# A fused attention and FP4 feed-forward pipeline: one product per bank for the softmax shift, one instruction for two tiles' statistics, and new orders of issue

## The chip, the cores and the metric

One core of a Trainium2 chip runs the whole program. The metric is the device time in microseconds of one execution. A core has a matrix engine (PE, with its weight loads shown as PEld), a vector engine (DVE), a scalar engine (ACT), a general engine (POOL) and a queue engine (SP) which here only issues transfers. They run side by side, each its own list of instructions in order, and wait for each other through counting semaphores.

## The reference

The input x has 32 sequences of 256 rows of 128 numbers. Four layers follow each other, each of the form x + f(layernorm(x)):

```python
x = x + attn_a(_layernorm(x), wq, wk, wv, wo, ...)   # 16 heads of 8, causal window of 32
x = x + ffn(_layernorm(x), w_gate, w_up, w_down)     # FP4 blocks of 16, inner width 352
x = x + attn_b(_layernorm(x), W_Q, W_K, W_V)         # one head of 128, causal
x = x + ffn(_layernorm(x), w_gate, w_up, w_down)
```

A layernorm subtracts the mean of a row and divides by sqrt(variance + 1e-5). In attn_a, q and k get an RMS norm of each head, then `softmax(scores)` over at most 32 allowed keys, then the product with v and the output projection. The feed-forward layer rounds its input and its hidden values to FP4 with a scale per block of 16.

## The kernel before

**Turns.** Each of the 32 sequences is two tiles of 128 rows. The kernel is a software pipeline written out by hand: turn t runs from -1 to 37, and in one turn every engine does each stage once, each for another sequence. The stages are A1 (layernorm, q, k, v), A2 (scores, softmax, values, projection), F 0 (first feed-forward), B (second attention) and F 1 (second feed-forward); their distances in turns are LAG_A1 = 0, LAG_A2 = 1, LAG_F = (2, 4) and LAG_B = 3. In the lists, `T1` and `T2` stand for one and two turns later, so `T2` work belongs to the older sequence. The order of the work on each engine is the order of the lines in its function `turn(T)`: POOL's from L467, ACT's from L662, DVE's from L1002, PE's from L1328, SP's from L327. No planner runs in the kernel. An engine whose next line waits holds back all that stands below it.

**Softmax shift.** `scores` (PE) adds a mask and the products of q and k into two banks `ps_s`, each of 128 rows by 8 windows of 64 columns. `smax` (L819, DVE) takes the negated maximum of each window: 16 numbers per row and tile, into `mx`. `smax_part1` (L826) rounds them to bf16 (`mx1`), `smax_part2` (L830) stores the rest (`mx2`). `shift` (PE) adds both parts to each bank, by two products of the identity with the part broadcast over the 64 columns: 4 products of 512 columns for each tile, 8 in a turn. `exp` (L558, ACT) then reads the shifted bank, with no bias of its own.

```python
for m in (mx1, mx2):
    z = mm(ps_s[b][:], identb[:], m[:, i, 8 * b:8 * b + 8].unsqueeze(2).to_broadcast([P, 8, WIN]),
           False, m is mx2)
```

**Statistics.** `stats` (DVE) runs four times in a turn, once for each layernorm. It issues one `bn_stats` (L719) for each of the two tiles, waits for them, and issues one `bn_aggr` (L723) for each, which joins the even and odd halves to mean and variance. `rstd` (POOL, L401 to L406) adds the epsilon, negates the mean, raises to the power -0.5 and multiplies: four small instructions. `normed` (L586, ACT) then scales the rows, one instruction per tile.

**Other names the change touches.** `x_max`, `x_scales`, `x_inverse`, `x_up`, `x_round` and `h_max`, `h_scales`, `h_inverse`, `h_up`, `h_round` are DVE's part of the FP4 rounding; `x_scaled`, `x_quantised`, `h_scaled`, `h_quantised` are POOL's; `x_lift`, `h_lift` (L568, L563) are ACT's. `o_sums`, `o_normed`, `o_bad_found`, `o_guarded` (L977 to L993, DVE) divide the attention's output by its sums. `values` (PE) multiplies the probabilities by v's windows, which SP's `place_v` copies into `v_win` by 16 transfers. `probs_transpose` and `probs_t_evac` share the bank `ps_pt`.

## Time and profile before

| | us |
|---|---|
| median of 3 runs | 912.27 |
| lowest and highest of them | 910.91, 916.04 |
| the profiled execution's own time | 909.51 |
| its span, first to last instruction | 907.7 |
| PE busy | 799.0 (88%) |
| DVE busy | 789.6 (87%) |
| ACT busy | 629.4 (69%) |
| POOL busy | 516.7 (57%) |

The span is that of the profiled execution; its own time holds 1.8 us around it. The busy time of an engine is the time in which at least one of its instructions runs. Matmuls are pipelined and their ends modelled, so PE counts as busy for a short tail behind each run of products. TensorE's granted clock was 0.97 of full speed over the span. A turn in the full stretch can be read off by the first product of `values`, which comes once in each.

### The profile page before, as it was taken

The page shows a single profiled execution, that of the slowest core. Times are in us where ns is not written, and L with a number is a line of the kernel's source. Part 1 is how long each engine was busy: PE and PEld are TensorE (multiplying, and loading weights), DVE is VectorE, ACT ScalarE, POOL GpSimd, SP SyncE. Part 2 cuts the span into 40 slices and gives each one's busy share as a digit, 9 for nine tenths or more (in the row PEclk, how much of TensorE's full clock was granted, in tenths as well). Part 3 has the DMA queues.
Part 4 walks back from the last instruction along what each step waited for, and adds up shares of the span by engine and source line. Part 5 has one row for each costly group of instructions (what it writes and reads, how often), then busy time and mean ns, then how long its engine had stood idle before and what let it go on. Part 6 is the DMA issues. An engine that isn't in the chain of part 4 may idle for free.

```text
span 907.7 us, 31202 instructions
## 1 busy us (share of the span) xinstructions
PE 799.0 (88%) x11121; PEld 574.9 (63%) x11121; DVE 789.6 (87%) x2486; ACT 629.4 (69%) x1484; POOL 516.7 (57%) x922
## 2 busy tenths in 40 slices
PE   3778999998999999999999999999999999997764
PEld 1445666666676766666666666666666676665542
DVE  5667899998999999999999999999999999997742
ACT  2546777777777777777777777777777777765431
POOL 4234465665666656666665665666666665654421
PEclk9989999999999999999999999999999999998875
DMA  2000000000011111000001111000001110000000
GB/s 65 20 18 18 19 18 20 13 21 22 22 25 24 26 24 25 12 23 22 22 24 25 25 25 25 16 19 24 22 22 25 25 25 19 14 16 22 7 6 12
DMA packets 59290, 19.36 MB, mean 21 GB/s; under 512 B 40896, under 2 KB 59136, under 8 KB 59136
## 3 DMA queue, kind: packets, MB, share of 16 engines
q1 hardware_dynamic: 58560, 17.10, 8.0%
q8 instruction: 90, 1.47, 0.7%
q14 instruction: 64, 0.52, 0.2%
q10 hardware_dynamic: 576, 0.26, 0.1%
HBM read 5.27 MB, written 4.19 MB: 10 GB/s over the span
## 4 chain that ended last, share of the span: by engine, by line
PE 52%; DVE 18%; issue 14%; POOL 4%; ACT 0%; POOLq 0%; DVEq 0%; ACTq 0%
PE ps_s L1079 10%; PE ps_m L1079 8%; PE ps_g L1079 8%; PE ps_x L1079 6%; PE ps_pt L1181 6%; PE ps_u L1079 5%; PE ps_a L1079 4%; DVE mx L819 4%; PE ps_x L1239 3%; DVE f_hu L742 2%; DVE f_bn L719 1%; DVE y_in L971 1%; PE ps_u L1232 1%; DVE o_n L993 1%; DVE o_n L982 1%
## 5 line engine op out<-in xcount | busy, mean ns | idle before, releaser
L445 POOL TENSOR_TENSOR f_hs<-f_h,h_inv 128x704 f32<-128x704 f32 x64 | 88.8, 1388 | 113.9 <-DVE h_inv L907 113.9
L453 POOL TENSOR_TENSOR f_hq<-f_hr,h_short 128x352 f32<-128x352 f32 x128 | 102.7, 812 | 51.2 <-DVE f_hr L745 51.0
L1079 PEld LDWEIGHTS ps_x<-wd_t,f_ht 128*128 128x128 f32 x768 | 105.8, 201 | 27.6 <-issue 12.4
L1079 PE MATMUL ps_x<-wd_t,f_ht 128*128 128x128 f32 x768 | 116.4, 290 | 4.1 <-ACT f_ht L497 4.1
L1079 PE MATMUL ps_g<-wgu_t,f_xt 128*128 128x352 f32 x256 | 102.7, 483 | 2.5 <-ACT f_xt L497 0.9
L428 POOL TENSOR_TENSOR f_xs<-f_xn,x_inv 128x256 f32<-128x256 f32 x64 | 54.8, 856 | 82.4 <-DVE x_inv L891 82.4
L1079 PE MATMUL ps_u<-wgu_t,f_xt 128*128 128x352 f32 x256 | 98.2, 465 | 0.1
L1239 PE MATMUL ps_x<-ident,f_hq 128*128 128x128 f32 x384 | 68.7, 290 | 33.2 <-POOL f_hq L453 14.1
L819 DVE TENSOR_REDUCE mx<-ps_s 128x8 f32<-128x512 f32 x128 | 82.4, 686 | 12.2 <-PE ps_s L1079 12.1
L563 ACT ACTIVATE f_hlift<-f_hs 128x704 bf16<-128x704 f32 x64 | 50.6, 791 | 55.4 <-POOL f_hs L445 55.4
L497 ACT ACTIVATE probs_t<-ps_pt 128x512 f32<-128x512 f32 x128 | 76.3, 596 | 13.3 <-PE ps_pt L1181 13.3
L437 POOL TENSOR_TENSOR f_xq<-f_xr,x_short 128x256 f32<-128x256 f32 x64 | 39.9, 623 | 77.5 <-DVE f_xr L745 77.5
L1239 PEld LDWEIGHTS ps_x<-ident,f_hq 128*128 128x128 f32 x384 | 45.6, 146 | 59.6 <-issue 41.6
L1181 PE MATMUL ps_pt<-ident,probs 128*128 128x128 f32 x512 | 79.1, 277 | 1.6 <-ACT probs_t L497 1.2
L1079 PE MATMUL ps_s<-k_st,q_t 32*32 32x256 f32 x2048 | 80.5, 382 | 0.0
L933 DVE SCALAR_TENSOR_TENSOR f_g<-f_tanh,ps_g 128x352 f32<-128x352 f32 x128 | 66.4, 519 | 14.4 <-ACT f_tanh L553 11.4
L497 ACT ACTIVATE f_ht<-ps_x 128x384 f32<-128x384 f32 x128 | 62.2, 486 | 23.7 <-PE ps_x L1239 21.0
L1079 PE MATMUL ps_s<-mx,identb 128*128 128x512 bf16 x256 | 72.0, 384 | 5.4 <-DVE mx L830 1.8
L558 ACT ACTIVATE probs<-ps_s 128x512 f32<-128x512 f32 x128 | 72.9, 596 | 1.1 <-PE ps_s L1079 0.8
L941 DVE TENSOR_TENSOR f_h<-f_g,ps_u 128x352 f32<-128x352 f32 x128 | 66.2, 517 | 6.8 <-PE ps_u L1079 0.7
L1181 PEld LDWEIGHTS ps_pt<-ident,probs 128*128 128x128 f32 x512 | 56.8, 141 | 20.3 <-issue 13.2
L553 ACT ACTIVATE f_tanh<-ps_g 128x352 f32<-128x352 f32 x128 | 58.8, 460 | 9.2 <-PE ps_g L1079 8.9
(164 smaller groups left out, 2087.0 us busy)
## 6 DMA issues: line engine op xcount, KB each, us to landing
v_win<-v_s SPq DMA_DIRECT2D x448, 16.0 KB, 1.8
x_ln<-in_L_attn_a_x_dram SPq DMA_DIRECT2D x32, 128.0 KB, 2.3
out_dram<-y_out SPq DMA_DIRECT2D x32, 128.0 KB, 2.1
v_win<-v_s SPq DMA_DIRECT2D x64, 8.0 KB, 1.8
ffn_raw<-in_L_ffn_w_down_dram SPq DMA_DIRECT2D x1, 176.0 KB, 2.6
ffn_raw<-in_L_ffn_w_gate_dram SPq DMA_DIRECT2D x2, 64.0 KB, 3.1
ffn_raw<-in_L_ffn_w_up_dram SPq DMA_DIRECT2D x2, 64.0 KB, 2.5
w_raw<-in_L_attn_a_wq_w_dram ACTq DMA_DIRECT2D x1, 64.0 KB, 2.1
```

Source lines behind the costliest of these rows:

```text
L428: pool.tensor_tensor(f_xs[:, c].rearrange("p i (b k) -> p (i b) k", k=FP4_BLOCK), f_xn[:, c].rearrange("p i (b k) -> p (i b) k", k=FP4_BLOCK),
L445: pool.tensor_tensor(f_hs[:, c].rearrange("p (b k) -> p b k", k=FP4_BLOCK), f_h[:, c].rearrange("p i (b k) -> p (i b) k", k=FP4_BLOCK), h_ ...
L453: pool.tensor_tensor(f_hq[:, c, i, 0:FF].rearrange("p (b k) -> p b k", k=FP4_BLOCK), f_hr[:, c, i * FF:i * FF + FF].rearrange("p (b k) -> ...
L497: return act.activation(out, in_, ACT.Copy)
L553: act.activation(f_tanh[:, c, i], ps_g[:, 0:FF], ACT.Tanh).then_inc(done[f"f_tanh_{c}"], 1)
L558: act.activation(probs[:, i, b], ps_s[b][:], ACT.Exp).then_inc(done["p"], 1)
L819: dve.tensor_reduce(mx[:, i, b * 8:b * 8 + 8], ps_s[b][:].rearrange("p (a c) -> p a c", c=WIN), AX, ALU.max, negate=True).then_inc(done["m ...
L933: dve.scalar_tensor_tensor(f_g[:, c, i], f_tanh[:, c, i], 1.0, ps_g[:, 0:FF], ALU.add, ALU.mult).then_inc(done[f"f_g_{c}"], 1)
L941: dve.tensor_tensor(f_h[:, c, i], f_g[:, c, i], ps_u[:, 0:FF], ALU.mult).then_inc(done[f"f_h_{c}"], 1)
L1079: return pe.matmul(out, lhsT, rhs, start=start, stop=stop, skip_group_check=True)
L1181: z = pe.transpose(ps_pt[:, a * P:a * P + P], probs[:, i, r, a * P:a * P + P], ident[:])
L1239: z = pe.transpose(ps_x[:, k * P:k * P + P], f_hq[:, c, i, k * P:k * P + P], ident[:])
```

## The change

The shift: `smax_part1` and `smax_part2` write both bf16 parts side by side into `mx_parts`, 32 columns for each bank, of which 16 are used. `mx_transpose` (PE) transposes the 64 columns of a tile into the bank `ps_pt`, `mx_transposed` (ACT) copies them to `mx_t`, and `shift` multiplies 16 rows of `mx_t` by 16 rows of a constant 0-and-1 selection `mx_sel` for each bank: 2 products of 512 columns for each tile. `selection` (POOL) makes `mx_sel` once. `probs_transpose` of a tile's first half now waits for `mx_t`. The statistics: one `bn_stats` reads both tiles interleaved, so that its even half is tile 0 and its odd half tile 1; `bn_aggr` is gone, and POOL's first instruction divides by 128 and adds the epsilon. All five lists have new orders; the boundary of a turn is at another place of the cycle in them.

```diff
-        a_bn = sb("a_bn", [P, TILES, 6])
-        a_mv = sb("a_mv", [P, TILES, 2])
+        a_bn = sb("a_bn", [P, TILES, 3])
...
-        mx1 = sb("mx1", [P, TILES, G * NJ], BF16)
-        mx2 = sb("mx2", [P, TILES, G * NJ], BF16)
+        mx_parts = sb("mx_parts", [P, TILES, 2, QD], BF16)
+        mx_t = sb("mx_t", [2 * QD, TILES, P], BF16)
+        mx_sel = sb("mx_sel", [2 * QD, 512], BF16)
...
+            def selection(T):
+                if T.seq(LAG_A1):
+                    return
+                pool.memset(mx_sel[:], 0.0).then_inc(sel_made, 1)
+                for n, m in enumerate((0, 1, 4, 5)):
+                    pool.wait_ge(sel_made, 1 + n)
+                    pool.affine_select(out=mx_sel[:], in_=mx_sel[:], compare_op=ALU.not_equal, fill=1.0, base=-8 * m,
+                                       pattern=[[-1, 8], [0, WIN]], channel_multiplier=1).then_inc(sel_made, 1)
...
-                pool.tensor_tensor(ve, mv[:, :, 1], ln_eps[:], ALU.add).then_inc(done[s.format("ve")], 1)
-                pool.tensor_tensor(nm, ln_zero[:], mv[:, :, 0], ALU.subtract)
+                pool.tensor_scalar(ve, bn[:, :, 2], 1.0 / D, LN_EPS, ALU.mult, ALU.add).then_inc(done[s.format("ve")], 1)
+                pool.tensor_tensor(nm, ln_zero[:], bn[:, :, 1], ALU.subtract)
...
+            def mx_transposed(T, i):
+                T.wait(done["mx_t_ps"], LAG_A2, TILES, i + 1)
+                T.wait(done["s_shift"], LAG_A2 + 1, 2 * TILES, 2 * i + 2)
+                copy(mx_t[:, i], ps_pt[0:2 * QD, 0:P]).then_inc(done["mx_t"], 1)
...
-                for i in range(TILES):
-                    z = dve.bn_stats(bn[:, i], x[:, i])
-                z.then_inc(done[vec], 1)
-                T.wait(done[vec], lag, len(steps), steps.index("stats") + 1)
-                for i in range(TILES):
-                    z = dve.bn_aggr(mv[:, i], bn[:, i])
-                z.then_inc(done[s.format("aggr")], 1)
+                dve.bn_stats(bn.rearrange("p i k -> p (i k)"), x.rearrange("p i d -> p d i")).then_inc(done[s.format("stats")], 1)
...
-                dve.tensor_copy(mx1[:, i], mx[:, i]).then_inc(done["mx1"], 1)
+                dve.tensor_copy(mx_parts[:, i, :, 0:8], maxima(i)).then_inc(done["mx1"], 1)
...
-                dve.tensor_tensor(mx2[:, i], mx[:, i], mx1[:, i], ALU.subtract).then_inc(done["mx2"], 1)
+                dve.tensor_tensor(mx_parts[:, i, :, 8:16], maxima(i), mx_parts[:, i, :, 0:8], ALU.subtract
+                                  ).then_inc(done["mx2"], 1)
...
-            def shift(T, i, b):
+            def mx_transpose(T, i):
 
                 T.wait(done["mx2"], LAG_A2, TILES, i + 1)
-                for m in (mx1, mx2):
-                    z = mm(ps_s[b][:], identb[:], m[:, i, 8 * b:8 * b + 8].unsqueeze(2).to_broadcast([P, 8, WIN]),
-                           False, m is mx2)
-                z.then_inc(done["s_shift"], 1)
+                if i:
+                    T.wait(done["pt"], LAG_A2, 2 * TILES, 2 * i)
+                else:
+                    T.wait(done["pt"], LAG_A2 + 1, 2 * TILES)
+                mm(ps_pt[0:2 * QD, 0:P], mx_parts[:, i].rearrange("p b a -> p (b a)"), identb[:]).then_inc(done["mx_t_ps"], 1)
+
+            def shift(T, i):
+
+                T.wait(done["mx_t"], LAG_A2, TILES, i + 1)
+                if i == 0 and T.seq(LAG_A2) == 0:
+                    pe.wait_ge(sel_made, 5)
+                for b in range(2):
+                    rows = slice(QD * b, QD * b + 16)
+                    mm(ps_s[b][:], mx_t[rows, i], mx_sel[rows], False, True).then_inc(done["s_shift"], 1)
```

The new order on each engine, starting where DVE takes up `o_sums` (PE: `values`) so that it can be laid beside the old one. Names after a slash are of the older sequence (`T2`), numbers are (stage, tile) as in the code:

```
DVE  o_sums/ o_normed/ o_bad_found/ h/(1,1) o_guarded/ h_max/1 b_sums/ h_scales/1 h_inverse/1 b_residual/
     a_residual/ f_stats0 f_stats1 smax(0,0) smax(0,1) f_residual/(0,0) smax_part1(0) smax_part2(0) h_up/1
     x_max0 x_scales0 x_inverse0 h_round/1 qk_clip f_residual/(0,1) b_stats x_up0 x_round0 x_max1 ms_sum
     smax(1,0) x_scales1 smax(1,1) x_inverse1 smax_part1(1) ms_eps smax_part2(1) seed f_residual/(1,0)
     gate(0,0) root_a h(0,0) x_up1 root_b x_round1 root_c gate(0,1) h(0,1) root_y h_max0 root_a h_scales0
     root_b f_residual/(1,1) h_inverse0 root_y a_stats gate(1,0) b_max h(1,0) h_up0 gate(1,1) h_round0
PE   values/ x4 up/(1,1) b_p_transpose/ qk_transpose b_values/ o_transpose/ h_transpose/(0,0) a_project/
     scores(0,0) scores(0,1) v/ down/(0,0) a_x_transpose mx_transpose(0) h_transpose/(0,1) shift(0) qk
     down/(0,1) probs_transpose(0,0) scores(1,0) h_transpose/(1,0) scores(1,1) probs_transpose(0,1)
     x_transpose0 down/(1,0) gate(0,0) up(0,0) mx_transpose(1) h_transpose/(1,1) gate(0,1) up(0,1)
     b_x_transpose shift(1) down/(1,1) x_transpose1 b_left_and_v gate(1,0) probs_transpose(1,0) b_scores
     up(1,0) gate(1,1) probs_transpose(1,1)
ACT  k_stacked o_transposed/ q_transposed h_t/(0,0) a_normed h_lift/1 v_evac/ f_normed0 a_x_transposed
     mx_transposed(0) h_t/(0,1) exp(0,0) exp(0,1) f_normed1 x_lift0 probs_t_evac(0,0) squares h_t/(1,0)
     x_t0 probs_t_evac(0,1) tanh(0,0) mx_transposed(1) x_lift1 b_normed tanh(0,1) h_t/(1,1) b_x_transposed
     exp(1,0) x_t1 exp(1,1) b_tv_evac tanh(1,0) probs_t_evac(1,0) h_lift0 tanh(1,1) probs_t_evac(1,1)
     b_exp b_p_transposed
POOL h_quantised/(0,0) x_biased a_rstd_nb h_quantised/(0,1) h_scaled/1 f_rstd_nb0 f_rstd_nb1 x_scaled0
     h_quantised/(1,0) x_quantised0 h_quantised/(1,1) b_rstd_nb x_scaled1 x_quantised1 h_scaled0 qk_normed
SP   store, load_x, place_v (before: load_x, place_v, store, of other sequences)
```

In the old orders `h_round/0` stood between `o_bad_found` and `o_guarded`, `h_up/1` between `smax_part1(0)` and `smax_part2(0)`, `f_stats1` behind `h_round/1`, and `a_residual` ahead of `b_residual`, which came after `f_stats0`. On POOL `a_rstd_nb` and `x_biased` came ahead of both `h_quantised/0`, and `f_rstd_nb1` behind `x_quantised0`. On ACT `f_normed1` stood behind `h_t/(1,0)`, and `a_normed` ahead of `h_t/(0,0)` as the last line of the turn.

## Rows read from the trace of the kernel before

**Rows 1.** Windows: fill, full stretch and drain; busy us of PE, PEld, DVE, ACT, POOL.
```profile
0.00:110.74 110.74, 78.48 (x1080) 49.66 (x1083) 73.92 (x231) 58.21 (x134) 43.77 (x96) 0.95 0.12 29
110.74:824.00 713.26, 668.60 (x9714) 487.58 (x9714) 670.77 (x2138) 543.16 (x1285) 444.33 (x778) 1.00 0.09 22
824.00:907.70 83.70, 51.94 (x340) 37.65 (x339) 44.91 (x119) 28.01 (x67) 28.57 (x49) 0.73 0.03 7
```

**Rows 2.** Timeline of PE over one turn: start, us, engine, line, operation, [idle before].
```profile
442.47 1.40 PE L1079 MATMUL ps_a<-v_win,probs_t 128*32 128x18 f32 x128
...
446.27 0.44 PE L1317 MATMUL ps_a<-ident,o_n 128*128 128x128 f32 x2 [0.90 <-DVE o_n L993]
...
452.31 1.04 PE L1079 MATMUL ps_s<-mx,identb 128*128 128x512 bf16 x4
...
454.81 0.30 PE L1079 MATMUL ps_s<-win_mask,identb 32*32 32x256 bf16 x8
454.93 0.61 PE L1079 MATMUL ps_s<-k_st,q_t 32*32 32x256 f32 x16
455.47 0.66 PE L1181 MATMUL ps_pt<-ident,probs 128*128 128x128 f32 x4
...
467.86 1.40 PE L1079 MATMUL ps_a<-v_win,probs_t 128*32 128x18 f32 x128
```

**Rows 3.** Timeline of DVE over the same turn.
```profile
442.20 0.88 DVE L742 SCALAR_TENSOR_TENSOR f_hu<-f_hlift,f_hs 128x704 f32<-128x704 bf16 x1
...
443.92 0.36 DVE L977 RECIPROCAL o_rs<-ps_a 128x32 f32<-128x32 f32 x1 [0.32 <-PE ps_a L1079]
...
444.98 0.89 DVE L745 SCALAR_TENSOR_TENSOR f_hr<-f_hlift,f_hu 128x704 f32<-128x704 bf16 x1
445.78 0.44 DVE L993 COPY_PREDICATED o_n<-o_bad,zeros 128x256 f32<-128x256 uint8 x1
...
448.55 0.49 DVE L719 BATCH_NORM_STATS2 f_bn<-y_in 128x6 f32<-128x128 f32 x2
...
449.23 0.58 DVE L971 SCALAR_TENSOR_TENSOR y_in<-ps_m,b_rs,y_mid 128x128 f32<-128x128 f32 x2
...
451.29 0.88 DVE L742 SCALAR_TENSOR_TENSOR f_hu<-f_hlift,f_hs 128x704 f32<-128x704 bf16 x1
...
464.72 0.42 DVE L907 RECIPROCAL h_inv<-h_short 128x44 f32<-128x44 f32 x1
...
467.59 0.88 DVE L742 SCALAR_TENSOR_TENSOR f_hu<-f_hlift,f_hs 128x704 f32<-128x704 bf16 x1
```

**Rows 4.** Groups of instructions of DVE by line, whole span.
```profile
L879 DVE TENSOR_REDUCE x_amax<-f_xn 128x16 f32<-128x256 f32 x64 | 26.5, 414 | 8.8 <-ACT f_xn L586 8.8
```

**Rows 5.** Groups of instructions of PE by line, whole span.
```profile
L1079 PE MATMUL ps_s<-mx,identb 128*128 128x512 bf16 x256 | 72.0, 384 | 5.4 <-DVE mx L830 1.8
```

**Rows 6.** Timeline of ACT over the same turn.
```profile
451.31 0.87 ACT L586 ACTIVATE f_xn<-y_in,f_nb,f_rstd 128x128 f32<-128x128 f32 x2
452.21 0.39 ACT L497 ACTIVATE a_xt<-ps_m 127x256 f32<-127x256 f32 x1
```

**Rows 7.** Groups of instructions of ACT by line, whole span.
```profile
L521 ACT ACTIVATE wqk_b<-ps_x 128x128 f32<-128x128 f32 x1 | 0.3, 278 | 1.3 <-PE ps_x L1079 1.3
```

**Rows 8.** Timeline of POOL over the same turn.
```profile
442.21 0.93 POOL L401 TENSOR_TENSOR a_ve<-a_mv,ln_eps 128x2 f32<-128x2 f32 x1
...
444.16 0.73 POOL L423 TENSOR_TENSOR x_ln<-x_ln,bias 128x256 f32<-128x256 f32 x1
445.94 1.65 POOL L453 TENSOR_TENSOR f_hq<-f_hr,h_short 128x352 f32<-128x352 f32 x2 [1.05 <-DVE f_hr L745]
448.31 1.39 POOL L445 TENSOR_TENSOR f_hs<-f_h,h_inv 128x704 f32<-128x704 f32 x1 [0.72 <-DVE h_inv L907]
...
450.74 0.20 POOL L406 TENSOR_TENSOR f_nb<-f_nm,f_rstd 128x2 f32<-128x2 f32 x1
```

**Rows 9.** Timeline of SP's queue, last copy into the window tile.
```profile
462.07 0.59 SPq L320 DMA_DIRECT2D v_win<-v_s  x1
```

258 lines of the change are left out of this document (130 added, 128 removed).

## The prediction

> **What bounds the kernel now.** I read the busy shares first. In the full stretch, from `values` of the fourth sequence to `values` of the last, there are 28 turns in 713.3 us, so 25.47 us a turn [rows 1]. PE is busy for 668.6 / 28 = 23.9 us of it and DVE for 670.8 / 28 = 24.0 us: both within 6% of full, while ACT has 19.4 us and POOL 15.9 us [rows 1]. A change that helps only one of the two would be caught by the other; this one takes work from both.
>
> Then I followed the chain of one turn in PE's and DVE's timelines, with time 0 where `values` starts, 442.47 [rows 2]. PE is a solid run of work until `values` ends. Then DVE leads: `o_sums` starts at 1.45, and from there through the guarded output, the hidden maxima, the residuals, the statistics, `smax` and its two parts DVE hardly stops until PE's `shift` starts at 9.84 [rows 2, 3]. PE has other work meanwhile, but waits for DVE, 0.90 us at `o_transpose` alone [rows 2]. From the shift PE is solid again up to the next `values` at 25.39, which is 15.55 us [rows 2]. So the turn has two parts: **A**, 9.84 us, set by `values` and a DVE chain, and **B**, 15.55 us, set by PE. The reader should see that a saving counts in A only on that chain, and in B only if PE does it.
>
> **The statistics.** One layernorm now takes DVE from 448.55 to 449.23, 0.68 us for four instructions [rows 3]. The new single one reads 256 numbers per partition. No row shows it on interleaved tiles. Bounds: a reduction of 256 numbers runs 0.41 us [rows 4], and in an unbroken list each instruction overlaps its follower by about 0.08 (0.88 or 0.89 long, next one 0.80 later [rows 3]), so 0.34 us at best; if the interleaved reading were no better than the four it replaces, 0.68. I take 0.34: a pair of the old ones runs 0.49 [rows 3], so some 0.28 each, and 128 numbers more make that 0.41, as in the reduction. That is 0.34 saved four times, 1.36 us of DVE a turn, of 24.0. Where the time is saved matters: in A one `stats` is halved but `f_stats1` is moved in, 0.68 becomes 0.34 + 0.34, no change.
>
> **DVE's new order.** Two long instructions leave A's chain: `h_round/0` (444.98 to 445.78, 0.80 us) and `h_up/1`, of the same size, which stood ahead of `smax_part2` [rows 3]. Nothing else of size enters. So `smax_part2` ends 1.6 us earlier after `values`, at about 8.2 in place of 9.8.
>
> **The shift.** Four products of 512 columns take 1.04 us and one alone 0.38 [rows 2, 5], so each further one costs (1.04 - 0.38) / 3 = 0.22. Eight become four: PE loses 0.87 us a turn. Added are two transposes of 128 columns, by the same rate 0.055 each, 0.11 in all. Net 0.76 us of PE a turn, or 0.8 of it in B if A's pair is counted as part of the block that starts at the shift. But the first shift gets a longer way: after part 2, the transpose (0.2 us to its end, an estimate), ACT's copy of 64 x 128, for which rows give 0.28 (128 x 128) and 0.39 (127 x 256) [rows 6, 7], I take 0.3, and two hand-overs of 0.05. That is 0.6 us, and `h_transpose/(0,1)`, 0.33 us that PE had to do anyway, covers half of it.
>
> **The queue that the copy stands in.** ACT does `f_normed0` (0.87) and `a_x_transposed` (0.39) before the copy [rows 6]. `f_normed0` waits for POOL: now `h_scaled/1` starts at 5.84 in this frame and the last small instruction ends at 8.47, 2.63 later [rows 8]. In the new order `h_scaled/1` stands behind the two halves of `h_quantised/0` (1.65), `x_biased` (0.73) and `a_rstd_nb`. The last takes 1.95 now, 442.21 to 444.16, because its first instruction is 0.93 long where small ones take 0.20; that one lies exactly under DVE's `h_up/0`, 442.20 to 443.08 [rows 3, 8], and in the new order only instructions that are not of this form run on DVE at that time. So I take 1.95 - 0.73 = 1.2 and 3.6 us in all from 1.45 on; `h_scaled/1` starts near 5.1, its values being ready near 5.0. Then `f_rstd_nb0` ends at 7.7, `f_normed0` at 8.6, `a_x_transposed` at 8.95, the copy at 9.25. The shift starts at about 9.35 in place of 9.84. So the copy is late by this queue rather than by the maxima.
>
> **Row groups.** A product with 16 rows uses one row group of the array. The 24 products of `scores` take 454.81 to 455.47, 0.66 us [rows 2]; at 0.11 for 256 columns they would take 2.6 in line. That is four at a time, the number of column groups, although the two banks also use two row groups. So I let the two shift products of a tile run one behind the other, 0.43 us. The Trainium skill (TensorEngine Tiling (Array Packing), Key Properties) says that different tiles can run in parallel; by that the pair would take 0.22 and the turn would lose 0.43 us more. The same section says that a change of tiling mode drains TensorE, which speaks against this change; the 0.66 us is just three rounds of 0.22, and shows no such drain around `scores`.
>
> **Costed at nothing.** POOL's `tensor_scalar` in place of a sum: 0.20 us as its small neighbours have now [rows 8]. The copies on ACT, 0.6 us a turn, lie in its 6 us of idle time. SP's new order: the last copy of v is issued at 462.07 and `values` starts 5.8 us later [rows 2, 9]; a turn shorter by 1.4 leaves room. `selection` runs once, in the fill. One stall is new: `h_up0` now comes 2.87 us after `h_inverse0` starts, over a path through `h_scaled` (1.39) and the lift [rows 3, 8]; with `a_stats` between them shortened by 0.34, DVE waits for up to 0.3 there. It stays outside the sum as long as DVE has slack: 24.0 - 1.36 = 22.6 us of work.
>
> **The sum.** A: 9.35. B: 15.55 - 0.87 + 0.055 = 14.7. A turn of 24.1 us, 1.4 less, and DVE with 22.6 us of work fits. Over 28 turns: -39 us. Fill and drain, 110.7 and 83.7 us [rows 1], run at part load; each layernorm on the way is 0.34 shorter and the last fill turns shrink like the others, against the longer way of the shift: -3 us (0 to -8). Total -42, from 909.5 of the profiled execution to 867.5. The median of the runs stands 2.8 above that execution, so I predict 870.
>
> **Rivals.**
> 1. *Waits vanish too.* If the new orders also spare the small waits, DVE sets the turn: 22.6 + 0.8 = 23.4. 2.0 x 28 + 3 = 59 less: 853. For it: every list is rewritten. Against it: the queue ahead of the copy. Chance 0.12.
> 2. *Row groups overlap.* 0.43 us less in a turn, 12 us beyond the forecast: 858. Against it speak the 24 products in 0.66 us. Chance 0.08. This is what the Trainium skill's page named above would give.
> 3. *The queue decides.* If `a_ve` keeps its 0.93 us [rows 8] at its new place ahead of `h_scaled/1`, all that hangs on it slips 0.7: shift at 10.1, turn 24.8, 0.67 x 28 + 3 = 22 less: 890. Chance 0.17. If it slips 1.4, nothing is left but noise: 912, chance 0.05.
> 4. *Slower: the interleaved statistics are slow.* The place is `bn_stats` on DVE, four times a turn. Up to about 0.5 us DVE's slack hides it; from 0.68 on DVE has more work than before. At 1.0 us DVE has 24.0 + 4 x 0.32 = 25.3 us of work, and with the 1.5 us idle that it has now a turn of 26.8: 948. For it: no row shows this form. Against it: the old form is no slower per number than the reduction of 256 [rows 3, 4]. Chance 0.08.
>
> **How the numbers follow.** The forecast, a turn of 23.7 to 24.5 us, has chance 0.50 and its own range 858 to 884. Rivals 1 and 2 lie below, 845 to 860. The range of 8 in 10 takes them in with most of rival 3: 848 to 900. What a measurement of this kernel can tell from no change is about 0.5%, 4.6 us. Faster by more: 0.50 + 0.12 + 0.08 + 0.16 = 0.86. Within: 0.06. Slower: 0.08.
>
> **What would show it.** One `bn_stats` of about 0.41 us; `o_sums` to the end of `smax_part2` 6.7 us in place of 8.3; the first shift pair starting about 9.35 after `values`; ACT's copy coming right behind `a_x_transposed`, with `mx_transpose` long done; `values` every 24.1 us. The prediction is wrong if `bn_stats` runs over 0.6 us, if the copy waits for `f_normed0` past 9.7, or if DVE's idle time stays at 1.5 us a turn while its work falls, which would mean that it, not PE's block B, sets the turn.

## The result and the profile after

The median went from 911.8 us (19 runs) to 908.2 us (19 runs), a ratio of 0.9944 with a 95% interval of 0.9928 to 0.9960. The change makes the kernel faster by half a per cent; the forecast was 870 with a range of 848 to 900, and the time lies outside it. The profiled execution took 908.84 us with a span of 907.0.

Busy time of the three stretches, cut at `values` of the fourth and behind `values` of the last turn, as in [rows 1]:

```profile
core 0: us, PE busy (x) PEld busy (x) DVE busy (x) ACT busy (x) POOL busy (x), PEclk, DMA share, GB/s
0.00:121.08 121.08, 87.38 (x1065) 54.55 (x1065) 71.37 (x196) 60.01 (x142) 45.38 (x98) 0.90 0.11 27
121.08:824.21 703.13, 669.96 (x9655) 477.54 (x9654) 643.50 (x1808) 551.97 (x1341) 440.94 (x779) 1.00 0.09 22
824.21:907.00 82.79, 51.45 (x340) 35.85 (x339) 43.41 (x101) 28.05 (x67) 30.18 (x49) 0.74 0.02 7
```

Three readings. The fill is 10.4 us longer than before (`values` of the fourth sequence at 121.08 in place of 110.67). The 28 full turns are 10.2 us shorter, 25.11 us each on average in place of 25.475, and the drain 0.9. And PE's busy time per turn has not changed: 669.96 / 28 = 23.93 against 23.9, though 0.76 us of products were to leave it; DVE's fell from 24.0 to 23.0.

The turn from `values` at 297.01 to that at 321.89, 24.88 us, is the commonest; the commonest one before was 25.39. PE's timeline of its part A, as in [rows 2]:

```profile
297.01 1.39 PE L1091 MATMUL ps_a<-v_win,probs_t 128*32 128x18 f32 x128
298.33 0.86 PE L1091 MATMUL ps_u<-wgu_t,f_xt 128*128 128x352 f32 x2
...
300.87 0.38 PE L1339 MATMUL ps_a<-ident,o_n 128*128 128x128 f32 x2
301.09 0.49 PE L1261 MATMUL ps_x<-ident,f_hq 128*128 128x128 f32 x3
301.89 0.71 PE L1091 MATMUL ps_a<-wo_t,o_t 128*128 128x128 f32 x4 [0.31 <-ACT o_t L503]
...
303.42 0.30 PE L1091 MATMUL ps_s<-win_mask,identb 32*32 32x256 bf16 x8 [0.15 <-PE ps_s L1091]
...
306.14 0.24 PE L1091 MATMUL ps_pt<-identb,mx_parts 128*64 128x128 bf16 x1 [0.37 <-DVE mx_parts L841]
306.31 0.55 PE L1261 MATMUL ps_x<-ident,f_hq 128*128 128x128 f32 x3
306.79 0.39 PE L1091 MATMUL ps_s<-mx_sel,mx_t 16*128 16x512 bf16 x2
307.11 1.13 PE L1091 MATMUL ps_m<-wqk_t,a_xt 128*128 128x256 f32 x4
```

DVE's timeline in the same stretch, as in [rows 3]:

```profile
303.10 0.77 DVE L731 BATCH_NORM_STATS2 f_bn<-y_in 128x6 f32<-128x256 f32 x2
304.28 1.29 DVE L827 TENSOR_REDUCE mx<-ps_s 128x8 f32<-128x512 f32 x2 [0.41 <-PE ps_s L1091]
...
305.91 0.18 DVE L841 TENSOR_TENSOR mx_parts<-mx,mx_parts 128x16 bf16<-128x16 f32 x1
```

and ACT's, as in [rows 6]:

```profile
300.00 1.57 ACT L623 ACTIVATE k_st<-ps_g,k_mask 128x256 f32<-128x256 f32 x4
301.44 0.40 ACT L503 ACTIVATE o_t<-ps_a 128x256 f32<-128x256 f32 x1
...
305.91 0.36 ACT L503 ACTIVATE a_xt<-ps_m 127x256 f32<-127x256 f32 x1
306.42 0.27 ACT L503 ACTIVATE mx_t<-ps_pt 64x128 bf16<-64x128 f32 x1
```

Of the kernel before, three lines beside those in [rows 2, 3] matter now. PE's timeline had a second wait, and the product behind the four transposes at 455.47 came late:

```profile
451.44 0.52 PE L1239 MATMUL ps_x<-ident,f_hq 128*128 128x128 f32 x3 [0.45 <-DVE y_mid L952]
...
456.06 0.30 PE L1079 MATMUL ps_s<-win_mask,identb 32*32 32x256 bf16 x8
```

and DVE's had `smax` starting where `b_residual` (449.23, 0.58 long) ended:

```profile
449.81 1.29 DVE L819 TENSOR_REDUCE mx<-ps_s 128x8 f32<-128x512 f32 x2
```

PE's waits at `o_transpose` (0.90 [rows 2]) and at `h_transpose` (0.45) are gone. Three others stand in their place, 0.31 for ACT's copy `o_t`, which stands behind the four key copies, 0.15, and 0.37 for the maxima. A is 9.78 long (9.84 before), B 15.10 (15.55 before). DVE itself now waits 0.41 ahead of `smax`, for PE's `scores`. `smax_part2` ends 9.08 after `values` (305.91 and 0.18 on DVE) where it had ended at 9.79 (452.09 and 0.17), and the first shift starts 0.70 behind that in place of 0.05.

To see where PE's 0.76 us went, I took from PE's timelines the slot of every group of products, from its start to the start of the next one, less the wait printed at that one, and summed by kind over one common turn:

```
us in a turn                        before (442.47)   after (297.01)
shift                                 1.74 (x8)         0.64 (x4)      -1.10
transpose of the maxima                -                0.34 (x2)      +0.34
h_transpose, x12                      1.40              1.96           +0.56
up, x8                                2.38              2.66           +0.28
qk_transpose, x4                      0.49              0.74           +0.25
qk, x4                                0.86              0.97           +0.11
b_p_, o_, a_x_, probs_transpose       3.49              2.95           -0.54
all others                           13.68             13.79           +0.11
work / waits / turn            24.04 / 1.35 / 25.39   24.05 / 0.83 / 24.88
```

So the shift saved more than forecast (1.10 against 0.87), and the slots of products that are the same as before took it back. They must be read with care, for three things are mixed in them. First, a wait shorter than 0.15 us isn't printed and stays in the slot of the group ahead. The 0.74 of `qk_transpose` is one: four such products take 0.44 elsewhere (318.86), and the weights of `b_values` behind them had to wait for ACT's copy `b_pt`, as PE's weight loads show:

```profile
300.10 0.74 PEld L1091 LDWEIGHTS ps_m<-b_tv,b_pt 128*128 128x128 f32 x6 [0.38 <-ACT b_pt L503]
```

Second, a group ahead of a printed wait is counted to the modelled end of its last product, 0.16 more than when its successor follows at once (`h_transpose` 0.49 at 301.09, 0.33 at 447.85), and the change has three printed waits where there were two. Third, some successors do come later beside a product of another tile size, as `qk` does (0.97). So the 24.05 holds waiting too, and the 0.83 understates it.

### The profile page after: what moved, and what is told of

The parts are those of the page before. It is cut to its first block, busy times and chain, and to the rows that moved or that the text cites. A ratio compares the mean times of both kernels' runs of the same rounds, so it can differ in the third digit from the quotient of the medians.

```text
span 907.0 us, 30890 instructions
## 1 busy us (share of the span) xinstructions
PE 808.8 (89%) x11057; PEld 567.9 (63%) x11057; DVE 758.3 (84%) x2103; ACT 640.0 (71%) x1548; POOL 516.5 (57%) x926
## 4 chain that ended last, share of the span: by engine, by line
PE 69%; issue 12%; DVE 8%; ACT 5%; POOL 5%; POOLq 0%; ACTq 0%; DVEq 0%
PE ps_s L1091 12%; PE ps_m L1091 9%; PE ps_u L1091 8%; PE ps_g L1091 8%; PE ps_x L1091 7%; PE ps_a L1091 7%; PE ps_pt L1203 6%; PE ps_x L1261 5%; DVE mx L827 4%; ACT k_st L623 3%; PE ps_g L1148 2%; PE ps_u L1254 1%; ACT o_t L503 1%; PE ps_pt L1091 1%; POOL f_hs L450 1%
## 5 line engine op out<-in xcount | busy, mean ns | idle before, releaser
L458 POOL TENSOR_TENSOR f_hq<-f_hr,h_short 128x352 f32<-128x352 f32 x128 | 100.8, 789 | 78.5 <-DVE f_hr L752 78.3
L1091 PEld LDWEIGHTS ps_x<-wd_t,f_ht 128*128 128x128 f32 x768 | 103.6, 201 | 18.3 <-ACT f_ht L503 16.8
L1091 PE MATMUL ps_u<-wgu_t,f_xt 128*128 128x352 f32 x256 | 103.0, 484 | 1.1 <-issue 0.8
L827 DVE TENSOR_REDUCE mx<-ps_s 128x8 f32<-128x512 f32 x128 | 84.5, 684 | 21.7 <-PE ps_s L1091 21.7
L1261 PE MATMUL ps_x<-ident,f_hq 128*128 128x128 f32 x384 | 71.2, 296 | 18.1 <-POOL f_hq L458 15.2
L1203 PE MATMUL ps_pt<-ident,probs 128*128 128x128 f32 x512 | 81.6, 283 | 2.9 <-ACT probs_t L503 1.6
L1203 PEld LDWEIGHTS ps_pt<-ident,probs 128*128 128x128 f32 x512 | 62.0, 145 | 34.1 <-issue 24.5
L1091 PE MATMUL ps_s<-k_st,q_t 32*32 32x256 f32 x2048 | 82.6, 392 | 0.0
L1261 PEld LDWEIGHTS ps_x<-ident,f_hq 128*128 128x128 f32 x384 | 43.2, 146 | 36.3 <-POOL f_hq L458 28.0
L749 DVE SCALAR_TENSOR_TENSOR f_hu<-f_hlift,f_hs 128x704 f32<-128x704 bf16 x64 | 56.7, 886 | 7.5 <-ACT f_hlift L574 7.5
```

The costliest lines, as they stand in the source:

```text
L458: pool.tensor_tensor(f_hq[:, c, i, 0:FF].rearrange("p (b k) -> p b k", k=FP4_BLOCK), f_hr[:, c, i * FF:i * FF + FF].rearrange("p (b k) -> ...
L749: return dve.scalar_tensor_tensor(out, lift, FP4_HALVES, xs, ALU.max, ALU.add)
L827: dve.tensor_reduce(mx[:, i, b * 8:b * 8 + 8], ps_s[b][:].rearrange("p (a c) -> p a c", c=WIN), AX, ALU.max, negate=True).then_inc(done["m ...
L1091: return pe.matmul(out, lhsT, rhs, start=start, stop=stop, skip_group_check=True)
L1203: z = pe.transpose(ps_pt[:, a * P:a * P + P], probs[:, i, r, a * P:a * P + P], ident[:])
L1261: z = pe.transpose(ps_x[:, k * P:k * P + P], f_hq[:, c, i, k * P:k * P + P], ident[:])
```

## The experiments

"Turn" is the commonest one of the full stretch, A and B its parts, "start" is `values` of the fourth sequence, all from the profiled execution of each kernel. Each ratio is to runs of the kernel before on the same chip.

```
kernel                       ratio  95% interval      median   A      B     turn    mean   start
before                       1.000                     911.8  9.84  15.55  25.39  25.475  110.67
the change                   0.9944 0.9928 to 0.9960   908.2  9.78  15.10  24.88  25.11   121.08
new statistics alone         1.0024 1.0007 to 1.0041   913.8  9.84  15.54  25.38  25.41   113.74
new shift alone              1.0267 1.0237 to 1.0297   936.2 10.51  15.21  25.72  26.00   123.47
new orders alone             1.0152 1.0127 to 1.0176   925.2  9.38  16.34  25.72  25.92   113.60
new orders and statistics    0.9993 0.9974 to 1.0012   912.0  9.28  15.88  25.16  25.43   115.79
SP's old order               0.9969 0.9952 to 0.9987   909.4  9.78  15.10  24.88  25.11   121.05
padded transpose and shift * 0.9893 0.9873 to 0.9914   902.3  9.72  15.06  24.78  24.98   117.86
padded transpose             0.9931 0.9907 to 0.9954   906.8  9.73  15.09  24.82  25.13   117.90
key copies split             0.9916 0.9892 to 0.9940   904.8  9.65  15.10  24.75  25.04   119.22
idle products in the fill    0.9932 0.9907 to 0.9958   905.7  9.78  15.10  24.88  25.09   117.48
all three *                  0.9805 0.9780 to 0.9831   895.7  9.60  15.05  24.65  24.88   113.13
 same, old shift             0.9910 0.9890 to 0.9931   904.6  9.16  15.88  25.04  25.31   111.66
 same, old statistics *      0.9987 0.9965 to 1.0010   910.1  9.68  15.48  25.16  25.40   117.98
```

In the traces of the kernels with the padded shift, those marked * and `gate_inside` below, one product of each pair of shifts has no record: they hold 64 such products and 128 weight loads for them, where the changed kernel has 128 of both. A printed shift there is the second of its pair, so A is counted from one product of 0.22 before it.

### The change in its parts

The new statistics in the old orders; the new shift in the old orders, its transpose and copy put close ahead of it; all five new orders with the old shift, with and without the new statistics.

```diff
 # stats_alone: before, and
-                for i in range(TILES):
-                    z = dve.bn_stats(bn[:, i], x[:, i])
...
+                dve.bn_stats(bn.rearrange("p i k -> p (i k)"), x.rearrange("p i d -> p d i")).then_inc(done[s.format("stats")], 1)
 # shift_alone: before, with mx_parts, mx_transpose, mx_transposed and shift of the change
 # orders_stats: the change, and
-                if T1.on(LAG_A2): mx_transpose(T1, 0)
-                if T1.on(LAG_A2): shift(T1, 0)
+                if T1.on(LAG_A2): shift(T1, 0, 0)
+                if T1.on(LAG_A2): shift(T1, 0, 1)
 # orders_alone: the same, with the old bn_stats and bn_aggr on semaphores of their own
```

> The kernel before with the merged statistics alone, in the old orders. Theory 1 (a saving counts only on the chain that sets the turn, and PE's block from the shift to the next values is as long as before): of the 1.36 us that DVE saves in a turn, only the 0.34 of f_stats0, which lies on the chain to the shift, shortens the turn. Turn 25.05 to 25.15 in place of 25.4, some 8 to 10 us less in all, 0.989 to 0.991 of before. Rival (DVE's whole work sets the turn): 1.3 us a turn, 36 us less, 0.96. Second rival (nothing, since PE is the bound): 1.00.

> The kernel before with the new shift alone: transposes where the shift products stood, the first pair of products behind one feed-forward transpose, the second where its last products stood. Theory 1 (each small product makes the next full product about 0.15 us later, and the first shift comes 0.6 us later through the transpose and ACT's copy): what PE saves goes there, a turn of 25.3 to 25.6, ratio 0.997 to 1.008. Rival (the terms of the forecast: PE loses 0.76 us of work and the way to the first shift costs 0.3 net): a turn of 24.9, ratio 0.985.

> The changed kernel with the old shift put back: four products of 512 columns for a tile, no transpose and no copy, everything else new. Theory 1: the first shift starts 0.6 us earlier after values, the block behind it is 0.45 us longer, so the turn is 24.7 to 24.9 against 24.9 of the changed kernel, ratio to before 0.985 to 0.995; the new shift is worth nothing. Rival (the new shift saves PE 0.76 us a turn): this kernel is 15 to 20 us slower than the changed one, ratio 1.01 to 1.015. If the slow start of the changed kernel comes from the new shift, its values of the first sequence start near 37 us again and not at 42; if from the new orders, near 42.

> The changed kernel with the old shift and the old statistics: the new orders alone (the old statistics are counted on semaphores of their own). Theory 1: the chain to smax is now set by PE's scores, with 0.4 to 0.6 us of slack on DVE, of which the two statistics ahead of smax take 0.68: a turn of 24.9 to 25.1, ratio 0.990 to 1.000. Rival (DVE's work decides): 1.3 us a turn more than with the new statistics, ratio above 1.02.

Alone, no part helps: 1.0024, 1.0267 and 1.0152. Only together do they come below 1. The new statistics in the old lists leave the turn at 25.38: DVE has 0.34 us less to do there, and spends part of it waiting for `scores` (its timeline in that kernel):

```profile
450.02 0.43 DVE L713 BATCH_NORM_STATS2 f_bn<-y_in 128x6 f32<-128x256 f32 x1
450.52 0.61 DVE L960 SCALAR_TENSOR_TENSOR y_in<-ps_m,b_rs,y_mid 128x128 f32<-128x128 f32 x2
451.28 1.29 DVE L808 TENSOR_REDUCE mx<-ps_s 128x8 f32<-128x512 f32 x2
```

DVE's timeline shows `smax` 0.15 behind the end of the instruction ahead of it, where before it followed without a gap. The new shift alone lengthens A by 0.67, since the transpose and ACT's copy come on top of a chain that nothing shortened, and shortens B by 0.34 only. In the new orders it costs A 0.50 (9.28 to 9.78) and saves B 0.78 (15.88 to 15.10). The new orders with the statistics give back 0.56 in A and cost 0.33 in B.

PE's timeline of `orders_stats` shows what B paid for:

```profile
309.87 0.83 PE L1068 MATMUL ps_g<-wgu_t,f_xt 128*128 128x352 f32 x2
...
311.90 0.83 PE L1068 MATMUL ps_g<-wgu_t,f_xt 128*128 128x352 f32 x2 [0.24 <-DVE f_g L922]
```

These are `gate(0,0)` and `gate(0,1)`, which write the same bank. The second waits until ACT's `tanh` and DVE's `gate` of the first have read it, 28 times in that trace and 8.4 us in all. The two stand 2.02 to 2.03 us apart here, in the change (312.46 and 314.49) and in `all_three` (302.25 and 304.27) alike. In the kernel before they were 2.39 apart, with `down/(1,0)` and a shift between them, and nothing waited. The new list of PE has less work between the two than that round trip lasts, so B isn't set by PE alone, and what is saved between them, the gain of the padded second transpose for one, saves nothing. No run moves the two gates apart again, so what that would give isn't shown.

### What sets A

```diff
 # h_round_first: before, and
+                if T2.on(LAG_F[0]): h_round(T2, 0)
                 if T2.on(LAG_A2): o_sums(T2)
                 if T2.on(LAG_A2): o_normed(T2)
                 if T2.on(LAG_A2): o_bad_found(T2)
-                if T2.on(LAG_F[0]): h_round(T2, 0)
                 if T2.on(LAG_A2): o_guarded(T2)
 # h_round_later: before, and
-                if T2.on(LAG_F[0]): h_round(T2, 0)
                 if T2.on(LAG_A2): o_guarded(T2)
+                if T2.on(LAG_F[0]): h_round(T2, 0)
 # stats_h_later: h_round_later with the new statistics
 # split_k: the change, ACT's list
-                if T1.on(LAG_A2): k_stacked(T1)
+                if T1.on(LAG_A2): k_stacked(T1, range(H4 - 1))
                 if T2.on(LAG_A2): o_transposed(T2)
+                if T1.on(LAG_A2): k_stacked(T1, [H4 - 1])
```

> Kernel before, with only DVE's h_round(0) of the older sequence moved ahead of o_sums to behind h_scales/1, that is 0.80 us later in its list (after o_guarded). Theory (A, the stretch from values to the first shift, is set in the kernel before by o_sums, o_guarded, PE's o_transpose, ACT's copy, the projection and scores): o_guarded comes 0.8 sooner, PE's wait of 0.90 at o_transpose goes, scores start up to 0.8 sooner, A falls from 9.84 towards 9.1 to 9.3 and the turn to 24.7 to 24.9; 28 turns give 14 to 20 us, 893 to 898, ratio 0.982. Rival 1 (my prediction's: the whole DVE chain up to smax_part2 sets A): h_round stays on that chain, only later, so the turn stays at 25.39, ratio 1.000. Rival 2 (PE has no slack: what is not waited at o_transpose is waited elsewhere, at h_transpose for h_round, which is now later, or by ACT's copies of the keys): turn 25.3 to 25.6, ratio 0.998 to 1.008, with PE's wait moved to h_transpose.

The kernel that ran under this name moved `h_round` ahead of `o_sums`, not behind `o_guarded` as its expectation says; it tests the opposite. It took 960.2 us, ratio 1.0497 (1.0459 to 1.0535). In PE's timeline:

```profile
503.61 0.44 PE L1317 MATMUL ps_a<-ident,o_n 128*128 128x128 f32 x2 [1.64 <-DVE o_n L993]
...
505.65 1.49 PE L1079 MATMUL ps_m<-b_tv,b_pt 128*128 128x128 f32 x6
...
508.26 1.65 PE L1079 MATMUL ps_x<-wd_t,f_ht 128*128 128x128 f32 x6
```

The wait at `o_transpose` grows from 0.90 to 1.64, and in this turn products then run at half speed for 7 us (`b_values` 1.49 where one turn earlier it took 0.83): the busy time by stretch gives a granted clock of 0.61 of 2.4 GHz over 8.2 us, so most of it is spent at 1.2.

```profile
core 0: us, PE busy (x) PEld busy (x) DVE busy (x) ACT busy (x) POOL busy (x), PEclk, DMA share, GB/s
478.00:503.00 25.00, 23.35 (x345) 17.09 (x332) 23.94 (x76) 19.41 (x46) 15.85 (x28) 1.00 0.10 23
503.60:511.80 8.20, 8.19 (x79) 6.22 (x80) 6.06 (x18) 3.81 (x9) 2.53 (x5) 0.61 0.00 1
```

Turns of 26.1 us, at the full clock, come between turns of 27.7 to 28.5 in which it falls, 13 of 28. So 0.74 us more waiting costs 1.6 us a turn (27.06 on average), 0.7 as the wait itself and the rest through the clock. In the full stretch of the kernel before, with 0.90 there, the granted clock was 1.00 throughout [rows 1]. The wait is 1.64 in the turns at full clock too, so what decides in which it falls isn't shown.

> Kernel before, with only DVE's h_round(0) of the older sequence moved from ahead of o_guarded to right behind it. Everything from h(1,1) on keeps its place in DVE's list; o_guarded ends 0.8 us sooner. (An earlier run had it moved ahead of o_sums instead, the other way, though its expectation described this move.) Theory 1 (the DVE chain from o_sums to smax_part2 sets A, as predicted): PE's wait of 0.90 at o_transpose goes, but the maxima come no sooner, PE waits elsewhere, the turn stays within 0.05 of 25.39, ratio 0.998 to 1.002. Theory 2 (PE's chain through o_transpose and scores sets A, with DVE slack behind it): scores start 0.3 sooner, when ACT's fourth key copy ends, and the turn falls to 25.1, ratio 0.991. Rival (h_quantised starts 0.4 later and h_transpose waits for it): turn 25.5 to 25.8, ratio 1.005 to 1.015.

> Kernel before with the new statistics and with h_round(0) right behind o_guarded, the lists otherwise as before. The statistics alone gave 1.0024 and a turn of 25.38, with DVE waiting 0.3 for scores instead. Theory (A had two chains of equal length, DVE's and that of o_guarded, o_transpose and scores, so only a cut in both shows): A falls by 0.3, the turn to 25.05 to 25.1, ratio 0.990 to 0.993. Rival (a third chain, the key copies or POOL's queue ahead of ACT's f_normed, is as long): the turn stays at 25.3 to 25.4, ratio 1.000.

`h_round_later` took 915.6 us, ratio 1.0031 (1.0015 to 1.0047), turn 25.50; `stats_h_later` 911.0 us, 0.9979 (0.9957 to 1.0001), turn 25.23. The first shows why the large wait was worth nothing. PE's timeline in it:

```profile
447.66 0.44 PE L1317 MATMUL ps_a<-ident,o_n 128*128 128x128 f32 x2 [0.22 <-DVE o_n L993]
448.54 0.30 PE L1079 MATMUL ps_s<-win_mask,identb 32*32 32x256 bf16 x8 [0.44 <-ACT k_st L612]
...
453.61 0.52 PE L1239 MATMUL ps_x<-ident,f_hq 128*128 128x128 f32 x3 [0.71 <-DVE y_mid L952]
```

0.90 has become 0.22 at the same place, 0.44 for the last key copy, and `h_transpose` waits 0.71 for `y_mid` in place of 0.45: the sum is the same, and `y_mid` is a step of DVE's list behind `smax`. With the new statistics on top, A falls to 9.68, 0.16 less, and the 0.45 for `y_mid` stays. Within a few tenths, three chains end at the first shift in the kernel before: DVE's list, the guarded output through `scores`, and ACT's key copies.

> The changed kernel with the copy of the attention's transposed output put ahead of the last of the four key copies on ACT. Theory: the way from values to the first shift is set by the key copies, the output's copy, the projection, the scores and the maxima, so 0.25 to 0.3 us on ACT is 0.25 us of a turn: 24.6 to 24.65, 7 us less. Rival: DVE's own list to smax sets it, 0.4 us behind at most; nothing below 0.1 us a turn.

In the changed kernel the key copies hold `o_t` back. With the fourth behind it, no wait is printed there any more, A falls by 0.13, the turn to 24.75, and the whole to 904.8 us, though the intervals of the two ratios still overlap.

### What the small products cost

```diff
 # pad_transpose: the change, and
-        mx_parts = sb("mx_parts", [P, TILES, 2, QD], BF16)
+        mx_parts = sb("mx_parts", [P, TILES, 4, QD], BF16)
...
-                mm(ps_pt[0:2 * QD, 0:P], mx_parts[:, i].rearrange("p b a -> p (b a)"), identb[:]).then_inc(done["mx_t_ps"], 1)
+                mm(ps_pt[:, 0:P], mx_parts[:, i].rearrange("p b a -> p (b a)"), identb[:]).then_inc(done["mx_t_ps"], 1)
 # pad_all: that, with mx_sel of 128 rows by 2 banks, and
-                    mm(ps_s[b][:], mx_t[rows, i], mx_sel[rows], False, True).then_inc(done["s_shift"], 1)
+                    mm(ps_s[b][:], mx_t[:, i], mx_sel[:, b], False, True).then_inc(done["s_shift"], 1)
```

> The changed kernel with the new shift on the full array: the transpose takes 128 columns of weights (the upper 64 zero), the shift products take 128 rows (all others zero). Theory: what follows a small product is late because its weights can't be loaded under it; then h_transpose behind the transpose falls from 0.50 to about 0.35 us, the pair of shift products rises from 0.32 to 0.43, the product behind it falls by 0.1: net 0.1 to 0.3 us less a turn, 3 to 8 us. Rival: small products cost nothing to their neighbours and two of them overlap: 0.2 us more a turn, 6 us more than the changed kernel.

> Changed kernel, with only the transpose of the maxima padded from 64 to 128 columns (the copy on ACT then has 128 rows in place of 64); the shift keeps its 16 rows per bank. What is computed is the same. Theory (a product that uses only part of the array costs its neighbours time, the transpose as well as the shift; but the two shift products of 16 rows partly overlap, 0.32 us apart in place of 0.43): the product behind the transpose starts about 0.15 sooner, twice a turn, and the overlap is kept, so a turn of 24.6 to 24.7 in place of 24.87 and 901 to 903 us, ratio to before 0.988, as good as with both padded (0.989). Rival 1 (only the shift's rows cost, through the qk products behind it): the turn stays at 24.87, ratio 0.994. Rival 2 (all of it comes from the transpose): turn 24.5, below the version with both padded, ratio 0.984.

Padding with zeros makes the array do more arithmetic and, with both padded, the kernel faster: 902.3 us. With the transpose alone it is 906.8, which the intervals don't tell from the change, where I had expected the two to be equal. With both padded the span fell by 6.9 us (907.0 to 900.1), of which 3.2 were gained before the fourth `values`, and 0.10 a turn behind it. Weight loads of the changed kernel (PEld, the second transpose of a turn):

```profile
312.83 0.49 PEld L1091 LDWEIGHTS ps_u<-wgu_t,f_xt 128*128 128x128 f32 x2
313.81 0.11 PEld L1091 LDWEIGHTS ps_pt<-identb,mx_parts 128*64 128x64 bf16 x1 [0.49 <-issue]
313.98 0.31 PEld L1261 LDWEIGHTS ps_x<-ident,f_hq 128*128 128x128 f32 x3
```

and those of the padded one (`all_three`), at the same place:

```profile
302.62 0.49 PEld L1093 LDWEIGHTS ps_u<-wgu_t,f_xt 128*128 128x128 f32 x2
303.21 0.10 PEld L1093 LDWEIGHTS ps_pt<-identb,mx_parts 128*128 128x128 bf16 x1
303.50 0.31 PEld L1266 LDWEIGHTS ps_x<-ident,f_hq 128*128 128x128 f32 x3 [0.20 <-issue]
```

The 128 x 64 load waits until the product ahead of it is through (0.49 of idle loader) and stands at the start of its own product, 313.81; the 128 x 128 load runs 0.29 ahead of its product at 303.50. The transpose's slot is 0.17 in the first case and 0.06 in the second, as I had forecast for it (0.10 for the first transpose of a turn, 295.96 to 296.06). The same is seen around `scores`, whose tiles are 32 x 32: in the kernel before, the four transposes at 455.47, which stand between two groups of `scores`, have their successor 0.59 later, where four elsewhere take 0.44. In the changed kernel four that only follow `scores` take 0.49 (311.08) and four that only stand ahead of them 0.53 (308.74). The Trainium skill (TensorEngine Tiling (Array Packing), Key Properties) says that a change of tiling mode drains TensorE; the trace agrees, in that the load of another tile size doesn't start before the product ahead is through. By the same page different tiles can run in parallel, and that is true as well: the two 16-row products last 0.39 together (306.79), one alone 0.38, and two in line 0.59 (459.92 in the kernel before). But their successor starts 0.32 after the first, not 0.22, and the `qk` products behind them take 0.97 in place of 0.86, so that the overlap has gained nothing.

### The old shift and the old statistics, once the rest is mended

```diff
 # all_three: the change with pad_all, split_k and warm
 # split_warm_old_shift: the same with the old shift, as in orders_stats
 # three_old_stats: all_three with two bn_stats and two bn_aggr
```

> Changed kernel with three edits together: transpose and shift both padded to the whole array, the transposed attention output copied on ACT ahead of the fourth key copy, and 21 idle products in the fill (they write a bank that is overwritten later; nothing else is left out). Alone they gave 0.9893, 0.9916 and 0.9932 where the change gives 0.9944. Theory (they lie in different places: B, A and the fill): the savings add up, 5.9 + 3.4 + 2.5 = 11.8 us below 908.2, so 896.4, ratio 0.983; turn 24.6. Rival (padding and the sooner scores end on the same wait, DVE's maxima or ACT's copy of them): only the larger counts, 900 us, ratio 0.987.

> The version with three edits (its ratio 0.9805, 895.7 us), but with the old shift: 8 products of the identity with the broadcast maxima's parts in place of transposes, copies and 4 products; new statistics, new orders, split key copies and the 21 idle products of the fill stay. Theory (the new shift saves PE 1.3 us of products a turn less 0.16 for the transposes and 0.3 of neighbours and one longer way, so some 0.5 us a turn net): turn 25.1 to 25.2, 28 turns x 0.5 = 14 us more, 908 to 910 us, ratio 0.995. Rival (the new shift is worth nothing, the gain of that version comes from its other edits): 895 to 899 us, ratio 0.981 to 0.985.

> The version with three edits (0.9805), with the old statistics: per layernorm two bn_stats and two bn_aggr, counted on semaphores of their own, at the places of the new order. DVE gets 1.36 us of work a turn back, 0.68 of it ahead of the maxima. Theory (in the new order DVE waits 0.45 for scores there, and both lists are nearly full, so 0.34 to 0.68 in A is more than that slack, less than its whole): A 0.2 to 0.4 longer and a turn of 25.0 to 25.3, ratio 0.992 to 1.000. Rival (the statistics are worth nothing, as in the kernel before alone): turn 24.65 to 24.75, ratio 0.981 to 0.984.

All three edits together give 895.7 us, 12.5 below the change and 17 below the kernel before. Against the same version with the old shift, 904.6, the turn is 0.39 shorter, half of the 0.76 forecast. The parts tell why: B falls by 0.83 (15.88 to 15.05), and A grows by 0.44 (9.16 to 9.60). PE's timeline of `all_three` at the first shift, and the weight loads of its two products:

```profile
295.96 0.23 PE L1093 MATMUL ps_pt<-identb,mx_parts 128*128 128x128 bf16 x1 [0.37 <-DVE mx_parts L843]
...
296.79 0.38 PE L1093 MATMUL ps_s<-mx_sel,mx_t 128*128 128x512 bf16 x1 [0.21 <-issue]
```

```profile
296.55 0.11 PEld L1093 LDWEIGHTS ps_s<-mx_sel,mx_t 128*128 128x128 bf16 x2 [0.22 <-ACT mx_t L503]
```

The 0.21 is not idle time but the first of the two products, whose record is missing. The loads wait 0.22 for ACT's copy of the transposed maxima, the transpose 0.37 for the maxima.

The old statistics in this version cost 14.4 us (910.1), 0.51 in the turn; by the ratios, which compare runs on the same chip, 1.9%. What was worth nothing in the old lists is worth 1.6 to 1.9% in the new ones.

### The fill

```diff
 # warm: the change, PE's list; the result goes to a bank that is written again before it is read
                 if T1.on(LAG_A1): qk(T1)
+                if T1.on(LAG_A1) and T1.seq(LAG_A1) == 0: warm(14)
...
                 if T1.on(LAG_A2): qk_transpose(T1)
+                if T1.on(LAG_A2) and T1.seq(LAG_A2) == 0: warm(7)
```

> The changed kernel with 14 idle products of 512 columns behind the first qk and 7 behind the first transposes of q and k, into a bank that nobody reads before it is rewritten. Theory: the changed kernel starts 10.5 us later into the full stretch because PE's granted clock rises to 2.4 GHz only near 62 us (products of the feed-forward layer take 1.54 and 0.96 there), where before it rose near 26; with the idle products it rises before 20 us, values of the fourth sequence come 6 to 10 us earlier, ratio to before 0.984 to 0.989. Rival: the late start is the order of the work, the clock does not matter in a stretch in which PE mostly waits; 0 to 1 us.

The fourth sequence reaches `values` 10.4 us later than before. New orders alone take 2.9 of it, with the statistics 5.1, the shift the other 5.3 (115.79 to 121.08). One cause is the clock. PE's timeline of the kernel before had

```profile
25.23 1.78 PE L1079 MATMUL ps_s<-mx,identb 128*128 128x512 bf16 x4
26.85 1.03 PE L1079 MATMUL ps_m<-wqk_t,a_xt 128*128 128x256 f32 x4
```

and that of the changed kernel

```profile
26.45 0.60 PE L1091 MATMUL ps_s<-mx_sel,mx_t 16*128 16x512 bf16 x2 [0.45 <-ACT mx_t L503]
26.99 2.07 PE L1091 MATMUL ps_m<-wqk_t,a_xt 128*128 128x256 f32 x4
```

The four products of `qk` take 1.03 in the one and twice that in the other, which is the ratio of the two levels, 2.4 and 1.2 GHz. The busy time by stretch of the changed kernel gives the granted clock of the rest of the fill (before: 1.00, 0.80, 1.00):

```profile
25.00:50.00 25.00, 19.99 (x276) 12.47 (x277) 10.88 (x27) 11.19 (x27) 6.23 (x11) 0.97 0.07 17
50.00:75.00 25.00, 17.97 (x228) 10.57 (x227) 14.10 (x38) 11.65 (x27) 7.08 (x11) 0.70 0.07 17
75.00:100.00 25.00, 22.02 (x312) 14.50 (x311) 16.54 (x45) 14.73 (x37) 7.81 (x16) 0.85 0.07 17
```

The column says 0.97 where the products still run at half speed, since it counts the time ahead of the trace's first clock record as full; there the durations are the better witness. Products reach full speed at 26.7 us before and at 45.0 in the change, which then falls back twice:

```profile
48.40:62.10 13.70, 12.12 (x98) 6.64 (x83) 6.41 (x17) 5.25 (x13) 2.44 (x6) 0.50 0.08 18
72.30:82.60 10.30, 8.78 (x73) 5.78 (x73) 4.48 (x12) 4.17 (x12) 4.27 (x11) 0.50 0.02 5
```

The kernel before falls back once, from 60.9 to 71.1. So up to the fourth `values` TensorE spends 37 us at the half level before, 43 with the new orders alone, 48 with orders and statistics, 69 in the change and 78 with the shift alone, and the fourth `values` comes at 110.67, 113.60, 115.79, 121.08 and 123.47, in the same order.

Ahead of `qk` the old shift was an unbroken 1.6 us of products; the new one is 0.6 with waits around it. With 21 idle products there, the fourth `values` comes at 117.48, 3.6 us sooner, and the whole takes 905.7, which the intervals don't tell from the change. The padded transpose, without idle products, has its fourth `values` at 117.90, so the 3.6 can't be put down to them alone. With all three edits it is at 113.13, with 40 us at the half level, so most of the loss was not of necessity. The times at the half level and at the start rise together, but how much of the loss is the clock and how much the longer way of the shift was not separated.

### The pauses inside values

```diff
 # sp_old: the change with SP's old order
 # swap_gate: PE probs_transpose(1,1) ahead of gate(1,1), ACT's evacuation ahead of tanh
 # values_spread: the change, PE's list
                 if T2.on(LAG_A2): values(T2, 0, 1)
+                if T2.on(LAG_F[1]): up(T2, 1, 1)
                 if T2.on(LAG_A2): values(T2, 1, 0)
                 if T2.on(LAG_A2): values(T2, 1, 1)
-                if T2.on(LAG_F[1]): up(T2, 1, 1)
 # gate_inside: all_three, gate(1,1) between the second and third group, ACT and DVE to match
```

> The changed kernel with SP's old order. In the changed kernel a turn is mostly 24.87 us, but every fourth or fifth is 0.4 to 1.3 longer, 0.24 us a turn on average, where PE pauses for about 0.7 us inside values, waiting for nothing that the profile shows. Theory: the store and the load of 128 KB, which now start 2 to 3 us ahead of values and end with it, hold up the fetch of PE's instructions; with the old order they start 2.6 us earlier, the long turns go, mean turn 24.9 to 24.95, 4 to 6 us less than the changed kernel, ratio to before 0.988 to 0.991. Rival: the pauses come from the densest stretch of PE's instructions itself; same time as the changed kernel, 0.994.

> Changed kernel, with PE's probs_transpose(1,1) ahead of gate(1,1) and ACT's probs_t_evac(1,1) ahead of tanh(1,1), as the kernel before has them. Open so far: in the changed kernel some turns last 25.6 to 25.8 in place of 24.87, and PE then pauses 0.7 us inside values with nothing that it waits for; 0.24 us a turn on average, 0.085 in the kernel before. Theory (what stands ahead of values matters, since the small products of values are then issued from a shorter lead): the pauses become as rare as before, the mean turn falls from 25.11 to 24.95, ratio 0.989 to 0.991. Rival (the pauses depend on how often the engine's instruction list has to be fetched, not on the order): they stay, mean turn 25.1, ratio 0.993 to 0.996.

> Changed kernel, with up(1,1), two products of 352 columns, moved from behind the four groups of values to between the second and the third. Theory (the pauses of 0.7 to 1.1 us inside values come because 128 small products with their 128 weight loads run faster than the engine gets its instructions): with a rest of 0.6 us in the middle they go, the mean turn falls from 25.11 to near 24.9; o_sums start no sooner or later than the last group, 0.6 later, and if that isn't waited for the ratio is 0.989. Rival 1 (the pauses have another cause, they come every 125 us or so whatever the order): they stay, 5 to 7 long turns, ratio 0.994. Rival 2 (the last group 0.6 later makes o_guarded late for o_transpose, which had some 0.3 to spare): turn 25.1 to 25.2, ratio 1.000.

> The version with three edits (0.9805), with PE's gate(1,1), two products of 352 columns, between the second and third group of values, probs_transpose(1,1) ahead of all four; ACT's and DVE's lists follow (evacuation ahead of tanh(1,1), h_round(0) ahead of gate(1,1)). Theory (a rest in the middle removes the pauses, and values now ends when it did): the turns of 25.6 to 26.1 go, mean 24.65 to 24.7 in place of 24.86, 5 us less, 890 to 892 us, ratio 0.975 to 0.977. Rival (DVE's gate(1,1) is now late, ACT's tanh being behind the evacuation, and pushes o_sums back by 0.4 or more): the pauses go but the turn is 24.9 to 25.1, ratio 0.983 to 0.990.

In the changed kernel nine of the 28 turns last 25.1 to 26.0 us, which adds 0.23 to the mean. In five of these PE stops for 0.47 to 0.93 us among the small products with nothing to wait for (PE's timeline of one):

```profile
446.92 1.16 PE L1091 MATMUL ps_a<-v_win,probs_t 128*32 128x18 f32 x104
448.75 0.41 PE L1091 MATMUL ps_a<-v_win,probs_t 128*32 128x18 f32 x24 [0.66 <-issue]
```

SP's order has nothing to do with it (0.9969, the same turns), nor what stands ahead of `values` (0.9936, the same within the interval). With two long products in the middle, the one pause that the trace shows there is 0.20, and the mean turn, 25.33, stands 0.08 above the commonest. But then the last group, `o_sums` and all behind it come later, the turn is 25.25 and the whole 914.7 us, 1.0026 (1.0008 to 1.0043). `gate_inside`, also with two long products in the middle, kept four pauses of 0.26 to 0.63 (a turn of 26.08) and lengthened A to 10.57: 905.8 us, 0.9933, where `all_three` had 0.9805. And the kernel before has the same unbroken run of 128 and one pause (1.25, at 214.9), `stats_alone` none. So the unbroken run isn't shown to be the cause: every kernel in the old orders has at most one such pause in its full stretch, every one in the new orders with an unbroken run four to seven. Why they come in some turns only, the last three large ones at 446.9, 572.8 and 698.9, 126 us apart, stays open.

## Why the prediction was wrong

The 42 us of the forecast were 39 from 28 turns and 3 from the ends. The turns gave 10.2 and the drain 0.9, and the fill took 10.4 back, which is the 0.7 by which the span fell; the medians, over more executions, are 3.6 apart.

**A was put on the wrong chain.** This is the step that failed: "Two long instructions leave A's chain", and "So `smax_part2` ends 1.6 us earlier". It ends 0.7 earlier (9.08 for 9.79), the 0.8 of `h_up/1`, which stood behind `smax`. The 0.8 of `h_round/0`, ahead of it, gave nothing: `smax` starts 7.27 after `values` (304.28 - 297.01) where it had started 7.34, because `scores` is not done sooner: key copies, `o_t`, projection, `scores` form a chain of the same length. My reading of [rows 3] was right in what it saw, that DVE hardly stopped, and wrong in what it took from that: two lists which both run without much idle time are both critical. PE's wait of 0.90, which I named, was the sign of the second, and I never asked where it would go. `stats_alone`, `h_round_later` and `stats_h_later` show it: DVE's list cut, the turn is 0.01 shorter; the other chain cut, 0.11 longer; both cut, 0.16 shorter.

**The longer way of the shift was sized right, but nothing covered it.** I took 0.6, half of it covered by `h_transpose`. From the end of the maxima's part to the first shift it is 0.70 where it was 0.05, so all of it lies in A, and it takes back the 0.7 that came: A is 9.78 for 9.84. With the same orders on both sides the new shift costs A 0.50 (0.67 in the old orders).

**B was right in its term and wrong in what was left out.** The shift saves 0.78 of B where I had 0.8. The new orders cost B 0.33, which I had at nothing: I took B to be set by PE alone, and they put `gate(0,0)` and `gate(0,1)` nearer to each other than the way over ACT and DVE between them lasts, 2.03 us, a printed wait of 0.24 in `orders_stats`. A turn of A 9.35 + B 14.7 became 9.78 + 15.10.

**Tiling.** I dismissed the drain since the 24 products of `scores` show none inside. The cost is not inside them, it is where the tile size changes, some 0.06 behind them and 0.09 ahead of them (0.59 for the four transposes between two groups, in place of 0.44, which stood in the timeline that I read). Rival 2, overlapping row groups, was true of the two products (0.39 together) but not of the turn: 0.11 a pair in place of 0.22, and that goes to the next product. Padding, which gives both up, is the better form by half a per cent.

**Fill.** Forecast -3 for both ends, measured +10.4 and -0.9: I let it scale with the full turns and didn't ask about the clock, which is at its half level for 69 us of it in place of 37.

**Irregular turns.** 0.23 us in the mean (0.085 before), 4 us in all, not foreseen; the turn that I read had none.

**Right.** One `bn_stats` takes 0.42 and its follower comes 0.34 later (two in 0.77), so rival 4 fell; `a_ve` takes 0.36 at its new place, not 0.93, so rival 3 did not decide; DVE's work fell by 1.0 us a turn on the busy time, of 1.36 forecast, and its idle time rose from 1.5 to 2.1, so its work alone doesn't set the turn; ACT's copy is 0.27 (0.3 forecast), and waits neither for `f_normed0` nor for `a_x_transposed` but for the transpose.

## What to carry to other kernels

When two engines' lists are both over 90% busy, list all chains that end at the point you mean to move, and give a saving its value only up to the next one; then test parts in the new surroundings, since a part that measures zero alone may be worth 1.6% with the rest. Where two products write the same bank, count the way over the engines that read it in between, and leave as much work between the two. A product's cost is its slot, which includes the weight load of its follower: before you replace long products by small ones, see whether the load of the small tile and the next one can still go ahead, and try the padded form. Look at the fill by itself, because it may run at another clock level than before, as it did here.

## What the hardware showed

A transpose of 128 columns was cheaper than one of 64: slot 0.06 to 0.10 against 0.17, as its weight load runs ahead. The Trainium skill (TensorE: Matmul & The Clock Gate, Weight-path perf modes) says that fast loading needs 128 weights that aren't FP32; both loads here last 0.10 to 0.11, so the trace shows the early start, not a faster load. Two 16-row products in different row groups ran side by side (0.39 together, one alone 0.38), and the next full product began 0.10 later than one product lasts. With a wait of 1.64 us on PE in each turn TensorE's clock fell to its half level for part of 13 of the 28 turns; with one of 0.90 it never did in the full stretch. And a run of 128 small products stopped for up to 1.5 us in some turns, with no wait that the profile shows.
